# Thirteen of a set's expert tiles moved behind the last batch's scatter, and two batches' gathers moved among the last set's tiles

**Profile.** The page is one execution under the profiler, slowest core; times in us unless marked ns, Lnnn a source line. Parts: engine busy times, 40 slices in busy tenths (PEclk is TensorE's granted clock), DMA queues, the critical chain, the costliest instruction groups (busy, mean ns, idle before and its releaser), DMA issues.

```text
span 966.8 us, 18515 instructions
## 1 busy us (share of the span) xinstructions
PE 717.7 (74%) x5753; PEld 565.6 (59%) x5753; DVE 687.4 (71%) x1936; ACT 614.2 (64%) x1584; POOL 600.0 (62%) x814
## 2 busy tenths in 40 slices
PE   3577866778777777666887799878887695986852
PEld 1345554556566656444666576757766674885852
DVE  2676887878788878775988788877787884462532
ACT  3697976987888678765887588768675484110000
POOL 4565655965566368886654388668675397244464
PEclk9999887999899879796999799879898798998985
DMA  2373534332233034211453345424553255688831
GB/s 73 82 198 88 143 91 145 111 91 77 61 128 87 17 116 142 67 51 34 132 155 102 83 150 160 123 64 122 168 169 104 69 149 157 202 249 260 262 117 34
DMA packets 86177, 116.83 MB, mean 121 GB/s; under 512 B 10516, under 2 KB 66239, under 8 KB 86079
## 3 DMA queue, kind: packets, MB, share of 16 engines
q1 hardware_dynamic: 81982, 107.26, 37.6%
q0 software_dynamic: 4096, 8.40, 2.8%
HBM read 92.99 MB, written 26.82 MB: 124 GB/s over the span
## 4 chain that ended last, share of the span: by engine, by line
PE 28%; DVE 25%; issue 15%; POOL 14%; ACT 13%; DMA 4%; SPq 1%; POOLq 0%; ACTq 0%; DVEq 0%; PEldq 0%
DVE modt L829 7%; POOL ering L574 7%; DVE nmax L1002 6%; ACT ering L776 5%; PE misc L1076 5%; PE tbank L1063 4%; ACT tring L724 4%; PE upbank L1117 3%; PE misc L1024 3%; PE upbank L1109 3%; POOL og L650 3%; PE sbank L1132 2%; POOL x_scratch L634 2%; DVE mid L979 2%; PE misc L1031 2%
## 5 line engine op out<-in xcount | busy, mean ns | idle before, releaser
L574 POOL TENSOR_TENSOR ering<-ering,rden 128x512 f32<-128x512 f32 (+3 forms) x512 | 356.3, 720 | 248.7 <-DVE rden L817 247.2
L776 ACT ACTIVATE ering<-sbank,nmax 128x512 f32<-128x512 f32 (+3 forms) x512 | 269.7, 531 | 99.7 <-DVE nmax L1002 95.1
L829 DVE SCALAR_TENSOR_TENSOR modt<-tring,ha,tbank 128x512 f32<-128x512 f32 (+1 forms) x384 | 250.1, 651 | 72.7 <-ACT tring L724 71.9
L724 ACT ACTIVATE tring<-tbank,hb,hs 128x512 f32<-128x512 f32 (+1 forms) x384 | 264.1, 714 | 49.1 <-PE tbank L1063 46.4
L1002 DVE TENSOR_REDUCE nmax<-sbank 128x1 f32<-128x512 f32 (+3 forms) x512 | 236.9, 484 | 54.6 <-PE sbank L1134 53.3
L1063 PE MATMUL tbank<-ident,ering 128*128 128x128 f32 x1280 | 223.1, 296 | 58.3 <-POOL ering L574 43.6
L1063 PEld LDWEIGHTS tbank<-ident,ering 128*128 128x128 f32 x1280 | 153.8, 152 | 92.7 <-POOL ering L574 55.2
L1132 PE MATMUL sbank<-kstack,qstack 128*128 128x512 bf16 (+3 forms) x512 | 147.5, 327 | 25.4 <-DMA kstack<-k_scratch 11.4
L776 ACT ACTIVATION_READ_ACCUMULATOR ering<-sbank,nmax 128x1 f32 x512 | 106.7, 208 | 0.0
L1134 PE MATMUL sbank<-causal,identb 128*128 128x128 bf16 x512 | 103.9, 234 | 0.0
L1117 PE MATMUL upbank<-wr,mid 128*128 128x128 f32 x488 | 73.9, 299 | 27.4 <-DVE mid L979 26.9
(11 more groups left out here) (158 smaller groups left out, 851.5 us busy)
## 6 DMA issues: line engine op xcount, KB each, us to landing
wr<-w_scratch SPq DMA_DIRECT2D x99, 578.0 KB, 4.3
qstack<-q_scratch SPq DMA_DIRECT2D x192, 32.0 KB
xg<-x_scratch SPq DMA_DIRECT2D x21, 256.0 KB, 3.1
o_scratch<-osl SPq DMA_DIRECT2D x21, 256.0 KB, 4.7
w_scratch<-L_ffn_W SPq DMA_DIRECT2D x16, 256.0 KB
q_scratch<-qpart SPq DMA_DIRECT2D x24, 128.0 KB, 2.8
k_scratch<-kpart SPq DMA_DIRECT2D x24, 128.0 KB, 2.6
kstack<-k_scratch SPq DMA_DIRECT2D x32, 96.0 KB
```

What stands on the lines that cost most here:

```text
L574: g.tensor_tensor(e, e, rden[:, h % ERING, i:i + 1].to_broadcast([P, w]), ALU.mult).then_inc(s_prob, 1)
L724: a.activation(tring[:, n % TRING, 0:w], tbank[:, c, 0:w], ACT.Tanh, bias=hb[:, h % H:h % H + 1], scale=hs[:, h % H:h % H + 1]).then_inc(s ...
L776: a.activation(ering[:, h % ERING, P_OFF[q]:P_OFF[q] + w], sbank[:, Q_BANK[i], Q_COL[i]:Q_COL[i] + w], ACT.Exp, bias=nmax[:, h % ERING, i: ...
L829: v.scalar_tensor_tensor(modt[:, mod_place(h), CHUNK_OFF[c]:CHUNK_OFF[c] + w], tring[:, n % TRING, 0:w], ha[:, h % H:h % H + 1], tbank[:, ...
```

**Old kernel.**

| what | value |
|---|---|
| time, median of 3 (lowest, highest) | 970.15 us (966.92, 970.16) |
| the profiled execution: time / span | 968.59 us / 966.8 us |
| PE, DVE, ACT, POOL busy share | 74%, 71%, 64%, 62% |
| mean granted TensorE clock | 0.896 |
| first `up` of tile 61 / places of batch 7 written by VectorE | 821.3 us / 870.9 us |
| last `osl` / end of the span | 932.9 us / 966.8 us |

**Reference program.**

```python
    x = _layernorm(x + attn(x))
...
    h = x @ W_in + b_in
    probs = softmax(t @ W_gate + b_gate)
    topv, topi = jax.lax.top_k(probs, 2)          # weights divided by their sum
...
    mid = relu(einsum('nd,edh->neh', t, W1) + b1)
    eout = einsum('neh,ehd->ned', mid, W2) + b2
    moe_out = einsum('ne,ned->nd', route, eout)
    out = moe_out.reshape(B, S, -1) @ W_out + b_out
    x = _layernorm(x + out)
```

**Change tried.** Of tiles 61 to 83 ten stand at steps 520 to 547, three steps apart, and thirteen at 551 to 563, one step apart. Tiles 84 to 98 stand at 564 to 578. The load of the last set's first rows is issued six steps later, at 557. The gathers of batches 5, 6 and 7 start at 568, 572 and 583, half a step apart, their `z` at 576, 582 and 588. `z` of batch 4 stays at 551, its `zT` at 553. In program order of a step on TensorE the transposes (`zT`, `xg`) stand ahead of `up` and `down`.

```diff
-MOE_FIRST = [136, 296, 424, 520, 555]
+MOE_FIRST = [136, 296, 424, 520, 564]
 MOE_EVERY = [8, 5, 4, 1.5, 1]
 SCATTER_EVERY = [4, 4, 4, 2, 0.25]
-GATHER_EVERY = [4, 4, 4, 2, 2, 1, 1, 0.5]
+GATHER_EVERY = [4, 4, 4, 2, 2, 0.5, 0.5, 0.5]
 U = [MOE_FIRST[g] + int(MOE_EVERY[g] * i) for g in range(NS) for i in range(TILES[g])]
+
+AMONG = 10
+for i in range(TILES[NS - 2]):
+    U[TILE0[NS - 2] + i] = MOE_FIRST[NS - 2] + (3 * i if i < AMONG else 2 * AMONG + 1 + i)
...
 Z_AT = {b: GATHER[b] + int(2 * NT * GATHER_EVERY[b]) + 2 for b in range(B)}
+
+GATHER[5], GATHER[6], GATHER[7] = 568, 572, 583
+Z_AT[5], Z_AT[6], Z_AT[7] = 576, 582, 588
...
-                    ready = SCATTERED_AT[QUAD_SET[q]]
+                    ready = SCATTERED_AT[QUAD_SET[q]] + (6 if QUAD_SET[q] == NS - 1 else 0)
```

**Estimate beforehand.** The prediction took TensorE, busy nine tenths of the time, to hold the last batch's chain: places near 857 us, last eviction about 940, then 31 us, end near 971 against 966.8, hence 973.5 us, between 965 and 980.

**After the run.** The kernel now needs 1.6% more time.

The changed kernel took 983.72 us (median of 4 runs, 980.18 to 985.55) beside 968.53 us for the kernel before on the same chip (964.88 to 970.16): ratio 1.0162, 95% interval 1.013 to 1.0193, so 1.6% slower. The forecast was 973.5 us, 965 to 980.

What follows compares the result with a forecast made beforehand.

Steps and rivals of the forecast that it cites:

- the 14 us by which the places were to come earlier: Last batch's chain: eight tiles of about 1.8 us leave it, so places come near 857 us instead of 871.
- the 70 us from batch 4's z to the last eviction: Behind the places: 26 tiles, some 5 us of turns and last downs, 1.4 us norm; about 870 to about 940.
- Batch 4's transpose would stop TensorE behind two of the thirteen tiles: TensorE at step 553: the transpose waits for batch 4's z, to about 870 us; scatter and z take GpSimd 13.3 us.
- An idle of some 8 us replaces the one of 6.65 us: TensorE ahead of batch 4's transpose: waiting for its z costs some 8 us where 6.65 us stood idle before.
- 26 tiles at 2.45 us, from the waits of the last set before: TensorE after batch 4's z: each tile takes up 1.13, down 0.89 and 0.43 us waiting for banks; 26 instead of 16.
- its slower case: Batch 5's z late at 578 and batch 3's gathers keeping the chain to 860, together 979 us; slower overall had chance 0.36.
- Batch 5's z comes too late for step 578: Sixteen gathers behind thirteen tiles' stores delay z past TensorE's transpose, both near 934; part of 979 us, no separate chance.
- The end, 31 us from the last eviction: After the last eviction: store, eight gathers, z, out and norm take 31 us, where the tail was 34 us.

**Why the prediction was wrong.**

**The main cause.** The change moved thirteen tiles behind the last scatter so that TensorE would work through it, but the transpose of batch 4's output kept its place in TensorE's order, behind two of the thirteen, and needs a z that GpSimd computes only after the scatter. So the scatter's time still stood open, and the moved tiles were simply added behind it: between the last batch's count of places and the stop TensorE started four tiles, fewer than the six of before. 26 tiles at 2.45 us followed the stop where the kernel before had 16, and the piece from the places to the last eviction grew from 62.0 to 90.1 us (ten times 2.45 is 24.5), while the chain ahead of the places gave back 7.3. With that z moved behind all thirteen tiles, and with it its transpose and what follows, the ratio fell from 1.0162 to 1.0049. Most of the rest is the tile's pace: with a tile's second matmul group (down) put ahead of the next tile's first (up), a tile takes 1.79 us. That alone gave 1.0110, and both edits together 1.0006. The kernel before, whose last 16 tiles also went at 2.45 us, was not run in that order.

Two terms of the forecast's sum failed: the 14 us by which the places were to come earlier (7.3 measured), and the 70 us from batch 4's z to the last eviction (76.5 measured).

- **Batch 4's transpose would stop TensorE behind two of the thirteen tiles: right.** GpSimd's 13.3 us for the scatter and that z measured 13.35. TensorE came later than forecast, 8.8 us behind the places instead of 5, and stood idle for 4.90 us instead of 8.
- **"An idle of some 8 us replaces the one of 6.65 us": the stop was in the sum, what comes after a stop was not.** The forecast counted all 26 tiles from that z on, 70 us with some turns and the norm, at full speed and without another wait. Measured are 76.5 us (876.1 to 952.6). Of the 6.5 us more, 1.93 are TensorE's wait for batch 5's z at the next transpose. Some 3.7 are matmuls at the lower clock behind the two stops: the first up took 1.71 us to the next row instead of 0.89, and from 944.69 to 949.00 us three groups of eight matmuls took 4.3 us instead of 2.7. Around the first stop the granted clock was 0.62, then 0.81, where the kernel without the stop had 1.00. Some 0.7 are the pace, 2.48 us on average. With that z moved behind the tiles the kernel was 1.13% faster, about 11 us: that is the price of the place of this transpose, stop and consequences together.
- **26 tiles at 2.45 us, from the waits of the last set before: right in mechanism and nearly in number.** With down ahead of up the waits ahead of the ups went and a tile took 1.79 us, so the read-out of the tile three before was the cause and not the weights' loads.
- **Places 14 us earlier: wrong; 7.3 us measured, counted from the first up.** The forecast took the work of eight tiles as time saved and its sum priced neither the waits nor the clock of what was left. From the first up to the places TensorE's idle time grew from 4.9 to 9.4 us: 4.5 us of the miss. Among its waits is one of 2.96 us for batch 3's z, which the forecast named and priced only in its slower case; with that z moved away the gate came 4.4 us or more sooner, but the places no sooner than in a kernel that leaves it there. TensorE's busy time fell by 11.8 us and not by 14, at a granted clock of 0.82 instead of 0.95: 2.2 us. Part of that differs from trace to trace: three kernels with the same work up to the places had a clock of 0.89 there, and their places came 8.0 to 10.5 us earlier than in the kernel before, still short of 14.
- **Batch 5's z comes too late for step 578: given as the strongest way to be slower, and it happened.** The gathers, which need the thirteen tiles' outputs in memory, started at 920.9 us, sixteen of them and z took until 944.1, and TensorE had arrived 1.93 us before. Together with the chain's delay it was priced at 979; the low clock after the stops was not in that price.
- **The end, 31 us from the last eviction: right, 31.2.** But moving the gathers is no gain: with the tiles left where they were the kernel took 968.14 us beside 968.48, since the last eviction came 3.0 us later for the 2.8 us saved.

In numbers: the trace's end came 12.8 us later than forecast (983.8 against 971). The start was 1.1 us earlier, the places stood 6.6 us later relative to it than forecast (42.3 for 35.7), the last eviction 7.1 us later relative to the places (90.1 for 83), and the rest was as forecast.

No run set the clock by itself, so what it costs is read from rows and from kernels with the same work, as above.

**What to carry to other kernels.**

Moving independent work into a gap on an in-order engine fills it only if no instruction that waits for the gap's end stands in the middle of that work; list the instructions of the engine between the moved work and the gap, and move them too. Count what the moved work costs in its new place, not in its old one: here a tile went from 1.79 us (ups at 877.19 and 878.98 in the kernel before), where another tile's matmuls stood between a bank's read-out and its next use, to 2.45 us. And price a stall with what it does to the clock behind it and to the next meeting of engines, not with its own length.

**What the runs showed of the hardware.**

- **With less to do TensorE ran at a lower clock, and not the same in every trace.** From the first up of tile 61 to the places the granted clock was 0.95 in the kernel before, with TensorE busy for 90% of the time, and 0.82 in the changed one, with 78%. Three kernels with the changed one's work in that stretch had 0.89, with 75 to 77%. In the changed kernel the up behind the 2.96 us wait for batch 3's z took 1.92 us and the one ahead of it 1.06 (847.09 and 840.82). In the kernel with down first the same up took 1.06 us behind a wait of 2.68. Full speed is 2.4 GHz, and a clock of 0.50, as in the last 14 us of both kernels, is 1.2 GHz. The Trainium skill, page "TensorE: Matmul & The Clock Gate", section "What's actually happening", says that the array's clock has just these two states, by how busy TensorE has been; the trace agrees: the mean of 0.83 between 840 and 850 us goes with rows of either speed, 1.92 and 1.06 us.
- **VectorE stood still beside GpSimd.** A VectorE comparison with two inputs in SBUF took 2.66 us instead of 0.22 while GpSimd multiplied and added batch 3's outputs; in the changed kernel four normalising instructions took 3.69 us together instead of 1.13 while GpSimd did the same for batch 6. The Trainium skill, page "SBUF — State Buffer", section "Who interferes with whom", says that a VectorE instruction with two SBUF inputs contends with a GpSimd instruction that reads SBUF, and that contention for the port pair they share is an exclusive lock. The trace agrees: the 2.66 us end at 849.01, GpSimd's product at 848.92. Which of the two came first can't be read, as GpSimd's spans are rough.
- **A DMA share near one was no proof that the loads set the pace.** At 2.45 us per tile the DMA engines were 92% busy and moved 292 GB/s (changed kernel, 890 to 940 us). With down first, at 1.79 us per tile apart from the transposes between groups of tiles, they moved 369 GB/s at a share of 1.01 (903 to 925 us), and TensorE was busy for 21.80 of those 22 us.
